# Row normalisation of the local layers on ScalarE instead of VectorE

**Trace summary.** How to read it: one execution, slowest core, us unless ns; L and a number is a source line. 1 busy time by engine, 2 the same in 40 slices (tenths; PEclk the granted TensorE clock), 3 DMA queues, 4 the chain that set the end, 5 groups by cost and what they waited for, 6 DMA issues and landing times. The chain is left out here.

```text
span 6939.8 us, 217494 instructions
## 1 busy us (share of the span) xinstructions
PE 6046.0 (87%) x78558; PEld 4283.0 (62%) x78558; DVE 5071.6 (73%) x14186; ACT 3941.9 (57%) x9650; POOL 2843.7 (41%) x2719
## 2 busy tenths in 40 slices
PE   6999878888988888888888888888888888789998
PEld 4666656666655666566566666665665665567675
DVE  4555435555657888888888888888888888578287
ACT  4777637776224555555556556555555555446365
POOL 0000010000003767667676666666676676330120
PEclk9999979999999999999999999999999999789999
DMA  1000000000002333333333334333333333110210
GB/s 35 26 26 26 28 22 31 29 29 23 10 10 85 105 84 86 90 96 87 84 102 90 81 81 109 80 83 90 96 87 84 99 87 84 40 41 16 88 35 24
DMA packets 297444, 435.36 MB, mean 63 GB/s; under 512 B 56750, under 2 KB 139966, under 8 KB 296318
## 3 DMA queue, kind: packets, MB, share of 16 engines
q1 hardware_dynamic: 280958, 405.64, 22.2%
q0 software_dynamic: 7936, 24.28, 1.2%
q10 hardware_dynamic: 8448, 4.20, 0.2%
HBM read 256.81 MB, written 111.28 MB: 53 GB/s over the span
## 5 line engine op out<-in xcount | busy, mean ns | idle before, releaser
L1068 PE MATMUL bank<-w_w,l_x 128*128 (+1 forms) x1536 | 866.7, 676 | 335.6 <-DVE l_by_sin L1385 275.2
L1000 POOL TENSOR_TENSOR l_rot<-l_rot,l_by_sin 128x512 f32<-128x512 f32 x768 | 962.1, 1275 | 283.9 <-DVE l_by_sin L1385 283.9
L1007 POOL TENSOR_TENSOR l_rot<-l_rot,l_norms 128x512 f32<-128x512 f32 x768 | 791.8, 1063 | 454.6 <-DVE l_norms L1406 454.6
L1381 DVE TENSOR_TENSOR l_rot<-bank,l_cos 128x512 f32<-128x512 f32 x768 | 517.4, 674 | 244.1 <-ACT l_squares L1263 243.8
L1068 PEld LDWEIGHTS bank<-w_w,l_x 128*128 128x128 f32 x1536 | 260.0, 198 | 630.5 <-issue 625.3
L1281 ACT ACTIVATE l_probs<-l_probs 128x512 f32<-128x512 f32 x384 | 241.2, 628 | 717.5 <-POOL l_probs L1014 717.5
L402 POOL DMA_DIRECT2D a_w<-in_a x23 | 13.0, 567 | 1478.7 <-PE bank L514 1355.5
L1020 POOL TENSOR_TENSOR l_probs<-l_probs,l_inverse 128x512 f32<-128x512 f32 x384 | 410.0, 1089 | 383.5 <-DVE l_inverse L1425 383.5
L1263 ACT ACTIVATE l_squares<-bank 128x512 f32<-128x512 f32 x768 | 459.5, 598 | 110.3 <-PE bank L1068 100.0
L1385 DVE TENSOR_TENSOR l_by_sin<-bank,l_sin 128x512 f32<-128x512 f32 x768 | 520.8, 678 | 0.9 <-POOL l_rot L1000 0.9
L601 ACT ACTIVATE a_probs<-bank,a_neg_max 128x256 f32<-128x256 f32 x780 | 363.2, 476 | 270.6 <-DVE a_neg_max L712 270.6
(11 more groups left out here) (264 smaller groups left out, 14128.3 us busy)
## 6 DMA issues: line engine op xcount, KB each, us to landing
l_v<-l_values SPq DMA_DIRECT2D x768, 256.0 KB, 4.8
l_values<-l_v_rows SPq DMA_DIRECT2D x192, 512.0 KB, 2.8
a_x<-normed_t SPq DMA_DIRECT2D x320, 128.0 KB, 2.0
l_stage_rows<-inner SPq DMA_DIRECT2D x98, 128.0 KB, 4.5
w_w<-in_w SPq DMA_DIRECT2D x6, 2048.0 KB, 10.2
l_shifted_half<-inner SPq DMA_DIRECT2D x98, 63.5 KB
f_w<-in_f SPq DMA_DIRECT2D x9, 514.5 KB, 3.2
a_w<-in_a POOLq DMA_DIRECT2D x18, 256.0 KB, 2.9
```

Source lines behind the costliest of these rows:

```text
L1000: nc.gpsimd.tensor_tensor(rot[s][n][:], rot[s][n][:], by_sin[n % 2][:], ALU.add).then_inc(summed, 1)
L1007: nc.gpsimd.tensor_tensor(mine, mine, along(norms[s][:, 8 * n:8 * n + 8], HD), ALU.mult)\
L1068: nc.tensor.matmul(rows_p[i][:], x[:, tile_of(i)], layer_w(layer, quad * QUAD, QUAD), start=True, stop=True).then_inc(rows_filled, 1)
L1381: nc.vector.tensor_tensor(rot[s][2 * a + i][:], rows_p[i][:], cos[:, i, :], ALU.mult)
```

**Starting point.**

| | before |
|---|---|
| time, median of 3 | 6932.34 us |
| time of the profiled execution | 6941.52 us |
| its span | 6939.8 us |
| busy: TensorE, VectorE, ScalarE, GpSimd | 87%, 73%, 57%, 41% |
| busy in 4000 to 4500 us: TensorE, VectorE, ScalarE, GpSimd | 434.73, 425.24, 291.09, 347.90 us |
| granted clock in 4000 to 4500 us | 0.96 |
| ScalarE copy of 64x256 from a bank (line 1256) | 361 ns |
| ScalarE copy of the transposed normalised rows, 128x256 (line 1298) | 565 ns |
| GpSimd 1/sqrt, 128x2 (line 1026), in one iteration | at 4007.29 us, 0.70 us long |
| VectorE's normalisation, four operations, in the same iteration | from 4013.97 to 4017.24 us |
| first operation of the rotation after it | from 4017.16 us |
| GpSimd's products of the rotated rows with the norms, ahead of `subtract_best` | from 4013.04 to 4017.15 us, after 2.37 us idle |
| TensorE's four feed-forward matmuls (line 1150), in the first half | 1.91 us at 4022.26; 1.10 us at 4004.66 in the second half before |
| VectorE's idle time before `hide_rows`, 3500 to 5500 us | 45.5 us |

**Reference program.**

```python
def shift_tokens(t):
    a, s = jnp.split(t, 2, -1)
    s = jnp.pad(s, ((0, 0), (1, 0), (0, 0)))[:, :-1]
    return jnp.concatenate([a, s], -1)
...
def ffn_layer(x, g, bln, W1, b1, W2, b2):
    mu = x.mean(-1, keepdims=True)
    var = ((x - mu) ** 2).mean(-1, keepdims=True)
    xn = (x - mu) / jnp.sqrt(var + 1e-05) * g + bln
    hg = xn @ W1 + b1
    a, gate = jnp.split(hg, 2, -1)
    return a * jax.nn.gelu(gate, approximate=False) @ W2 + b2
for i in range(DEPTH):
    x = attn_layer(shift_tokens(x), Wqkv[i], q_scale[i], k_scale[i], Wo[i]) + x
    x = ffn_layer(shift_tokens(x), ln_g[i], ln_b[i], W1[i], b1[i], W2[i], b2[i]) + x
return x
```

**Patch.** ScalarE computes each normalised row as scale x row + offset, with scale = 1/sqrt(variance + eps) and offset = -mean x scale, where VectorE computed (row - mean) x scale. GpSimd computes the offset with two more operations on 128x2. ScalarE does it for iteration g + 1 at the end of iteration g, just ahead of `move_heads` of the second half, where VectorE did it at the start of iteration g + 1.

```diff
@@ GpSimd
                 def deviations(g):
                     pool.wait_ge(stats_ready, 2 * g + 2)
+                    reached(pool, normed, g)
                     nc.gpsimd.tensor_tensor(rstd[:], mean_var[:, :, 1], eps[:], ALU.add).then_inc(var_ready, 1)
-                    pool.wait_ge(var_ready, g + 1)
-                    nc.gpsimd.tensor_tensor(rstd[:], rstd[:], core.minus_half[:, 0:2], ALU.pow).then_inc(rstd_ready, 1)
+                    pool.wait_ge(var_ready, 3 * g + 1)
+                    nc.gpsimd.tensor_tensor(rstd[:], rstd[:], core.minus_half[:, 0:2], ALU.pow).then_inc(var_ready, 1)
+                    nc.gpsimd.tensor_tensor(offset[:], mean_var[:, :, 0], minus_one[:], ALU.mult).then_inc(var_ready, 1)
+                    pool.wait_ge(var_ready, 3 * g + 3)
+                    nc.gpsimd.tensor_tensor(offset[:], offset[:], rstd[:], ALU.mult).then_inc(rstd_ready, 1)
@@ ScalarE
+                def normalise_rows(g):
+                    act.wait_ge(f_filled, 4 * g + 1 if not isinstance(g, int) or g <= LAST else f_fill(g - 1) + 2)
+                    act.sem_inc(begun, 1)
+                    act.wait_ge(rstd_ready, g + 1)
+                    act.sem_inc(begun, 1)
+                    mine = rows_of((g + NB - 2) & (NB - 1))
+                    for i in range(2):
+                        for half, rows in enumerate((mine[:, i, 0:D // 2], shifted_half[:, i, :])):
+                            last = nc.scalar.activation(normed_rows[:, i, half * (D // 2):(half + 1) * (D // 2)], rows,
+                                                        ACT.Identity, scale=rstd[:, i:i + 1], bias=offset[:, i:i + 1])
+                    last.then_inc(normed, 1)
...
                         if o == 0:
                             move_normed(g)
+                        else:
+                            normalise_rows(g + 1)
                         move_heads(h, o)
@@ VectorE
-                def normalise_rows(g):
-                    dve.wait_ge(rstd_ready, g + 1)
-                    dve.wait_ge(f_filled, 4 * g + 1 if not isinstance(g, int) or g <= LAST else f_fill(g - 1) + 2)
-                    mine = rows_of((g + NB - 2) & (NB - 1))
-                    for i in range(2):
-                        for half, rows in enumerate((mine[:, i, 0:D // 2], shifted_half[:, i, :])):
-                            last = nc.vector.scalar_tensor_tensor(normed_rows[:, i, half * (D // 2):(half + 1) * (D // 2)], rows,
-                                                                  mean_var[:, i, 0:1], rstd[:, i:i + 1].to_broadcast([P, D // 2]),
-                                                                  ALU.subtract, ALU.mult)
-                    last.then_inc(normed, 1)
...
                 def iteration(g, last=False):
-                    normalise_rows(g)
                     for o in range(2):
                         h = 2 * g + o
```

**Outcome.** New time over old: 0.9519, so faster.

The kernel after takes 6602.83 us (median of 3 runs, 6596.15 to 6607.65) against 6932.34 us. The ratio is 0.9519, with a 95% interval of 0.9502 to 0.9536: 4.8% faster, 329.5 us, or 3.43 us for each of the 96 iterations.

A forecast was written before the change was run, and what follows sets the result against it. No engine is full; each local-layer iteration was taken as a loop of waits between VectorE, TensorE and ScalarE. About 3.0 + 0.6 = 3.6 us x 96 = 345 us, less 20 us: 6932 - 325 = 6607 us; predicted 6610, range 6530 to 6730.

The forecast's parts named there:

- 3.6 us an iteration gained: Local layers, 96 iterations: about 3.0 us from the earlier rotation plus 0.6 us from VectorE's shorter wait, 345 us in all.
- The normalisations lie on the path, 3.4 us on VectorE, and the rotation comes 2.7 us earlier: Iteration head: 3.4 us leave VectorE; the rotation, then bound by the first square, starts 2.7 us earlier, as does TensorE's projection.
- the idle time of 0.95 us ahead of the normalisations: VectorE, iteration head: 0.95 us idle before the removed operations, counted as lying on the path with them.
- The feed-forward matmuls keep the full clock, and 0.6 us of VectorE's wait for them comes back: TensorE hardly idles, so matmuls of 1.91 us after the gap keep full clock; 0.6 of VectorE's average 0.9 us returns.
- 3.0 us for the earlier rotation: Iteration head: about 3.0 us an iteration gained by taking the normalisations off VectorE ahead of the rotation.
- 0.6 us for the clock: Feed-forward: 0.6 us an iteration of VectorE's wait for TensorE's matmuls regained because they keep the full clock.
- GpSimd's products still hold back the score shift, and this costs nothing: GpSimd's product runs to 4017.15; ScalarE's second exponential waits for a TensorE projection, so the early start isn't lost.
- ScalarE's four activations fit into a wait of 1.51 us: ScalarE, before the heads: four 64-column activations take 1.45 us at most, where it idles 1.51 us.
- The bound of 0.36 us for one: ScalarE: each 64-column activation takes at most the 0.36 us of a 256-column copy.
- 0.2 us an iteration are lost to the added work: ScalarE's four activations and GpSimd's two tiny operations (about 0.4 us): 0.2 us an iteration taken back, 20 us in all.

**Why the prediction was right.**

The forecast was 6610 us (6530 to 6730), by 3.6 us an iteration gained and 0.2 us lost. Measured: 6602.8 us, 3.43 us an iteration.

**The main cause.** VectorE's four normalisations stood at the head of the iteration, between the norm factors and the rotation on which TensorE's next projection waits, and just there GpSimd runs four products of about 1 us each. An operation of VectorE that reads two inputs from SBUF lasted until the product running beside it ended: the first, which started about 0.1 us before the end of a product (a quarter of 4.11 us after 4013.04 us), took 0.28 us, the other three 1.07 to 1.08 us. The timeline of the kernel before shows it, VectorE's steps locked to GpSimd's 1.03 us:

```profile
4013.04 4.11 POOL L1007 TENSOR_TENSOR l_rot<-l_rot,l_norms 128x512 f32<-128x512 f32 x4 [2.37 <-DVE l_norms L1406]
...
4013.97 0.28 DVE L1445 SCALAR_TENSOR_TENSOR l_normed_rows<-inner,l_mean_var,l_rstd 128x64 f32<-128x64 f32 x1 [1.01 <-DVE l_norms L1406]
4014.17 1.07 DVE L1445 SCALAR_TENSOR_TENSOR l_normed_rows<-l_shifted_half,l_mean_var,l_rstd 128x64 f32<-128x64 f32 x1
4015.16 1.08 DVE L1445 SCALAR_TENSOR_TENSOR l_normed_rows<-inner,l_mean_var,l_rstd 128x64 f32<-128x64 f32 x1
4016.16 1.08 DVE L1445 SCALAR_TENSOR_TENSOR l_normed_rows<-l_shifted_half,l_mean_var,l_rstd 128x64 f32<-128x64 f32 x1
4017.16 0.68 DVE L1381 TENSOR_TENSOR l_rot<-bank,l_cos 128x512 f32<-128x512 f32 x1
```

Where the products end early, the stretching ends with them: in the iteration in which they run from 4096.02 to 4100.07 us, the third normalisation still takes 1.08 us, and the fourth, which starts at 4100.07 us, takes 0.27 us. Three runs show that this, and not the amount of work or the engine, was the price. With four such operations on constants put back in that place, and ScalarE still normalising, the kernel took 6941 us. With six one-input operations of 0.86 us in all in the same place it took 6609 us. With the normalisation kept on VectorE but moved to the end of the iteration before, where GpSimd is idle, its operations took 0.27 to 0.28 us (medians) and the kernel took 6600.5 us, as fast as with ScalarE. The Trainium skill, page "SBUF — State Buffer", section "Who interferes with whom", states that a VectorE instruction with two SBUF inputs contends with a GpSimd instruction that reads SBUF. The same page of the Trainium skill, section "Summary: rules for kernel authors", states that the second of the two to issue is fully blocked until the first finishes. The trace agrees: 1.07 us beneath products of 1.03 us, 0.27 us without them, and for the rotation, one of whose inputs is in PSUM, 0.69 us beneath the products in the kernel after and 0.68 us elsewhere.

**Step by step.**

- *The normalisations lie on the path, 3.4 us on VectorE, and the rotation comes 2.7 us earlier.* Right in size: the rotation starts 0.03 us after the first square ends, and TensorE's wait for its product fell from 2.92 to 0.17 us an iteration (145.9 us in 50 iterations, 9.4 us in 55.5). Incomplete in cause: the forecast took 3.4 us for the work itself. Four unstretched operations take 0.9 us from start to end, and six one-input operations of that length cost nothing in the 1.27 us that VectorE waits for the first square. Nor was the idle time of 0.95 us ahead of the normalisations won: VectorE still idles there, for the 1.27 us named.
- *The feed-forward matmuls keep the full clock, and 0.6 us of VectorE's wait for them comes back.* Right in mechanism, too small in size. That wait fell from 0.91 to 0.07 us. The clock alone was worth more: with TensorE's gap filled by 18 transposes in the kernel before, the granted clock stayed at 1.00 in place of 0.96, and the time fell by 1.8%, 124 us or 1.3 us an iteration, with every operation of VectorE in its old place. The kernel after, with ScalarE's normalisation left out, has neither the gap nor the late rotation; it took another 237 us less (6601.4 us on the same chip), 2.5 us an iteration. So the forecast's 3.0 us for the earlier rotation, which was more than the 2.7 us by which it had the rotation start earlier, came out at 2.5 us, and its 0.6 us for the clock at 1.3 us; that two such misses nearly cancel is luck.
- *GpSimd's products still hold back the score shift, and this costs nothing.* Right as far as the trace shows. Behind the earlier rotation GpSimd begins to sum the rotated rows only when its products end, at 4014.53 us, though VectorE's part was ready at 4013.01 us, so the score shift comes 5.27 us behind the start of the rotation where it came 3.87 us behind it. But ScalarE's second exponential came 9.24 us behind that start, held up by a projection on TensorE, and comes 7.35 us behind it now.
- *ScalarE's four activations fit into a wait of 1.51 us.* Right, as far as runs that were not made together can be compared. They take from 4007.81 to 4009.24 us in the iteration shown, 1.43 us, and with them left out the kernel took 6601.4 us against 6602.8 us. The bound of 0.36 us for one was wrong, though: one takes 0.425 us, and four fit only since each starts 0.33 to 0.35 us after the one before. The Trainium skill, page "ScalarE: Activation LUTs", section "What ACT_TABLE_LOAD costs", has 186 ns + 0.833 ns an element + 93 ns for each operand that is a column; for 64 elements with a scale and a bias column that is an estimate of 425 ns, and the trace agrees with 425 ns.
- *0.2 us an iteration are lost to the added work.* Not seen in any run or trace; a loss of up to 0.3 us is not excluded either, since the kernel after and the one without the work on ScalarE were not measured together, and their ratios to the kernel before are 0.9519 and 0.9479. GpSimd's two operations take 0.20 us each and move its following sums back; one effect is seen, in the first of the small steps by which VectorE computes the norm factors, which lasts until those sums end (0.44 us at 4007.75 us, mean 338 ns against 231 ns before), but VectorE waits 1.27 us for the first square further on, which is longer than that delay.

So the total was met by more than the mechanism. The forecast had the place on the path right, and with it most of the gain. It had not seen why the four operations were so long, and its parts were off with opposite signs: too much for the earlier rotation, too little for the clock, and 0.2 us taken back for a loss that nothing shows, with 3.6 us as the gross gain where 3.43 us came.

**What to carry to other kernels.**

Before moving a short operation to another engine, look at how long one takes in its different places: if the same form takes 0.27 us here and 1.07 us there, see what the other engines run beside it, and first try another place on the same engine. An operation's price is the wait that it makes on the path, which includes what it does to TensorE's clock: here gaps of some 2.7 us, behind which the clock fell to half in a part of the iterations, cost a further 1.3 us an iteration on average. Idle time ahead of a fixed wait is free room, and its length says how much can be put there: 1.43 us in 1.51 us cost nothing, 3.46 us in 2.4 us cost 0.9 us.

**What the runs showed of the hardware.**

- An operation of VectorE on 128x64 with two inputs from SBUF took 0.27 us alone and 1.07 us beneath GpSimd's products on SBUF tiles; one with a single input took 0.21 us beneath the same products. GpSimd's products hardly changed: means of 1.063 us before and 1.055 us after, over the whole execution.
- A tensor_scalar on 128x32 in SBUF, with one input, was stretched too: 0.44 us from 4007.75 us, ending 0.03 us after GpSimd's sum, which ended at 4008.16 us; in the kernel before it takes 0.21 and 0.24 us in the two halves shown.
- TensorE's granted clock fell to 0.50 in some iterations and not in others, after the same wait: behind a wait of 2.70 us at 4018.69 us the four projections took 3.78 us, behind one of 2.76 us at 4141.72 us they took 2.18 us at a granted clock of 1.00.
